# Edge aggregation of a two-layer graph network: edge weights and row numbers read from PSUM, time features as a maximum on DVE

**Trace summary.** One profiled execution on the slowest core, in us unless ns is written; L12 is line 12 of the kernel. 1 busy time (PEld: TensorE's weight loads), 2 busy tenths in 40 slices (PEclk: granted clock), 3 DMA queues, 4 the chain that ended last, 5 costly groups with the idle time before them and its releaser, 6 DMA issues. The chain is left out here.

```text
span 2609.8 us, 39367 instructions
## 1 busy us (share of the span) xinstructions
PE 2051.2 (79%) x11659; PEld 1644.0 (63%) x11660; DVE 1177.2 (45%) x2293; ACT 629.6 (24%) x1947; POOL 1264.0 (48%) x1244
## 2 busy tenths in 40 slices
PE   0277688803999999998369999993989789999991
PEld 0153367602766666665269999992556778888880
DVE  9711211102766666666742222223855534444433
ACT  0020033201322222222313333332634111111110
POOL 1777777776777777775303333332312033333330
PEclk9985599955999999999559999997989599999996
DMA  6121111112222222223151111115500401111115
GB/s 224 20 37 26 26 26 26 26 23 60 48 55 47 54 47 54 47 55 24 39 165 35 36 37 36 37 33 154 152 7 7 129 29 32 32 32 32 33 32 151
DMA packets 166914, 141.28 MB, mean 54 GB/s; under 512 B 82543, under 2 KB 144594, under 8 KB 166739
## 3 DMA queue, kind: packets, MB, share of 16 engines
q1 hardware_dynamic: 122203, 84.69, 11.8%
q0 software_dynamic: 38144, 51.97, 8.4%
q10 hardware_dynamic: 6520, 4.05, 0.5%
HBM read 100.61 MB, written 40.01 MB: 54 GB/s over the span
## 5 line engine op out<-in xcount | busy, mean ns | idle before, releaser
L797 POOL DMA_INDIRECT D_hg<-table,D_pay x440 | 465.4, 1058 | 139.4 <-issue 133.2
L459 POOL DMA_INDIRECT slots<-A_pay,A_ids x416 | 411.5, 989 | 146.1 <-issue 121.7
L1350 POOL DMA_INDIRECT ys<-E_y,M_place x112 | 149.1, 1331 | 548.6 <-DVE E_y L1555 291.1
L881 PE MATMUL bank<-D_val,D_hot 128*125 128x325 f32 x880 | 280.2, 441 | 2.1 <-DVE D_val L832 2.1
L1509 PEld LDWEIGHTS bank<-E_xT,E_w 128*128 128x128 f32 x2240 | 256.0, 193 | 17.9 <-issue 17.9
L1509 PE MATMUL bank<-E_xT,E_w 128*128 128x128 f32 x2240 | 266.4, 279 | 0.0
L842 DVE TENSOR_TENSOR G_agg<-G_agg,bank 125x325 f32 x440 | 216.0, 491 | 47.3 <-DVE G_agg L842 20.9
L1342 POOL DMA_INDIRECT E_xt<-xn_rows,M_token x112 | 146.4, 1307 | 181.5 <-SPq L113 145.6
L1396 PEld LDWEIGHTS bank<-E_xT,E_w 128*128 128x128 f32 x1792 | 210.1, 193 | 2.8
L1396 PE MATMUL bank<-E_xT,E_w 128*128 128x128 f32 x1792 | 210.3, 276 | 0.0
L1409 PE MATMUL bank<-M_w_out,E_hT 128*128 x896 | 202.8, 379 | 0.8 <-DVE E_y L1431 0.8
(11 more groups left out here) (335 smaller groups left out, 3248.4 us busy)
## 6 DMA issues: line engine op xcount, KB each, us to landing
W_w_in<-in_L_ffn_w_T SPq DMA_DIRECT2D x32, 341.0 KB
W_w_in<-in_L_ffn_W_T SPq DMA_DIRECT2D x16, 512.0 KB
M_w_out<-in_L_ffn_W_T SPq DMA_DIRECT2D x8, 1024.0 KB
slots<-A_fill SPq DMA_DIRECT2D x8, 935.0 KB
D_pay<-slots SPq DMA_DIRECT2D x110, 68.0 KB, 1.9
D_hg<-table,D_pay POOLq DMA_INDIRECT x440, 2.4
slots<-A_pay,A_ids POOLq DMA_INDIRECT x416
A_pay<-in_edge_attr SPq DMA_DIRECT2D x16, 400.0 KB
```

Of the source, the lines that this page charges most:

```text
L459: gp.indirect_dma_start(g["slots"], bass.IndirectOffsetOnAxis(ap=ids[0:lanes, b, u:u + 1], axis=0), pay[0:lanes, b, u, :], None).then_inc( ...
L797: gp.indirect_dma_start(hg[:, b, j, :], None, g["table"], bass.IndirectOffsetOnAxis(ap=pay[:, b, j, AT + 1:PAY].bitcast(I32), axis=0)).the ...
L881: pe.matmul(bank[4 + j][0:P, 0:VW], hot[:, b % VR, j, :], val[:, b % VR, j, :], start=True, stop=True).then_inc(s_main, 1)
L1350: gp.indirect_dma_start(g["ys"], bass.IndirectOffsetOnAxis(ap=place[:, t:t + 1], axis=0), y[:, t % 2, :], None).then_inc(s_st[t % 2], 16)
```

**Old kernel.**

| What | Before |
|---|---|
| median of three runs | 2617.84 us |
| profiled execution: time, span | 2611.51 us, 2609.8 us |
| busy over the span: PE, DVE, ACT, POOL | 2051.2, 1177.2, 629.6, 1264.0 us |
| gathers L797 (POOL): instructions, busy, mean | 440, 465.4 us, 1058 ns |
| idle time of POOL before the gathers, "issue" | 133.2 us |
| last sum of stage D, L842, starts at | 1236.6 us |
| 800 to 900 us, inside stage D: busy PE, DVE, ACT, POOL | 93.08, 70.05, 29.23, 77.45 us |
| granted TensorE clock from 800 to 900 us | 1.00 |
| values L832 (DVE, 1024 elements), mean | 1222 ns |
| one-hot L826 (DVE, 500 elements), mean | 673 ns |
| first logits sum L815 (DVE, 16 elements), mean | 175 ns |
| bias matmul L907 (PE, x220): busy | 77.4 us |
| bias add of stage F, L1013 (POOL, x5): busy | 19.33 us |
| last statistics of stage F, L997 (DVE), end | 1281.36 us |

**Task.**

```python
# first layer, per edge (src -> dst), 4 heads, features x of 64
e = exp(leaky_relu(el[src] + er[dst], 0.2))
rowsum = segment_sum(e, src)
out = [segment_sum(e[:, h:h+1] * x[dst], src) / max(rowsum, EPS)[:, h] ...]   # h = 0..3, as later written
out = elu(out + b)
...
# second layer, per edge, attributes of 32
time_feat = relu(edge_attr @ W_time.T + b_time)          # 64 wide
sums = segment_sum(time_feat, src)
counts = segment_sum(1, src)
node_time_feat = sums / max(counts, 1)[:, None]
```

**Patch.** In stage D the row numbers are copied to PSUM once, and the one-hot comparison L826 reads them there. ScalarE writes the exponential twice, once to PSUM, where the multiplication L832 reads it, and once to `val` for the sum. The matmul that added the bias of the time features is gone; z is kept without bias, and VectorE computes max(z, -bias) in place of ScalarE's ReLU. Since relu(z + bias) = max(z, -bias) + bias, stage F adds count x bias with two GpSimd instructions over 125 x 1600 elements. The `el` result moves from bank 3 to bank 2, and its semaphore is merged with that of the features. Semaphore names are cut from the diff.

```diff
@@ -753,24 +753,29 @@
         attr = st.sb("attr", [128, 2, G * AT])
         attrT = st.sb("attrT", [128, 2, 128])
         wt = st.sb("wt", [128, G, HD])
-        bt = st.sb("bt", [1, G, HD])
+        bt = st.sb("bt", [128, HD])
         z = st.sb("z", [128, 2, G, NH])
         val = st.sb("val", [128, VR, G, VW])
...
+        el_ps = bank[2][:, G * HD:G * HD + G * NH]
+        row_ps = bank[3][:, 256:256 + P]
+
+        def w_ps(p):
+            return bank[3][:, p * G * NH:(p + 1) * G * NH].rearrange("p (j h) -> p j h", j=G)
...
         @block.sync
         def _(sp):
+            sp.dma_start(bt[:, :], a["L1_gnn_b_time"].unsqueeze(0).broadcast_to([128, HD])).then_inc(s_bt, 16)
             sp.wait_ge(s_zero, 1)
             for j in range(G):
                 sp.dma_start(wt[AT * j:AT * j + AT, j, :], a["L1_gnn_W_time_T"]).then_inc(s_w, 16)
-                sp.dma_start(bt[:, j, :], a["L1_gnn_b_time"].unsqueeze(0)).then_inc(s_w, 16)
 
             def load(q, r, b):
                 wait_count(sp, s_val, q - RING + 1)
@@ -787,7 +792,7 @@
         @block.gpsimd
         def _(gp):
             gp.iota(row_no[:, :], [[1, P]], base=0, channel_multiplier=0,
-                    allow_small_or_imprecise_dtypes=True).then_inc(s_start, 1)
+                    allow_small_or_imprecise_dtypes=True).then_inc(s_rows, 1)
 
             def fetch(q, r, b):
                 wait_count(gp, s_val, q - RING + 1)
@@ -807,12 +812,17 @@
             v.memset(wt[:, :, :], 0.0).then_inc(s_zero, 1)
             v.memset(val[:, :, :, O_C:O_C + 1], 1.0).then_inc(s_start, 1)
             v.memset(agg[:, :, :], 0.0).then_inc(s_start, 1)
+            v.wait_ge(s_rows, 1)
+            v.tensor_copy(row_ps, row_no[:, :]).then_inc(s_start, 1)
+            v.wait_ge(s_bt, 16)
+            v.tensor_scalar(bt[:, :], bt[:, :], -1.0, None, ALU.mult).then_inc(s_neg, 1)
+            v.wait_ge(s_neg, 1)
             v.wait_ge(s_start, 3)
 
             def logits(q, r, b):
                 v.wait_ge(s_hg[b], r * (16 * G) + 16 * G)
-                v.wait_ge(s_el, q + 1)
-                v.tensor_tensor(z[:, b % 2, :, :], bank[3][:, 0:G * NH].rearrange("p (j h) -> p j h", j=G),
+                v.wait_ge(s_time, q + 1)
+                v.tensor_tensor(z[:, b % 2, :, :], el_ps.rearrange("p (j h) -> p j h", j=G),
                                 hg[:, b, :, HD:TAB], ALU.add).then_inc(s_z0, 1)
 
             def leaky_relu(q, b):
@@ -823,7 +833,7 @@
             def make_hot(q, r, b):
 
                 v.wait_ge(s_pay[b], r * 16 + 16)
-                v.tensor_tensor(hot[:, b % VR, :, :], row_no[:, :].unsqueeze(1).broadcast_to([128, G, P]),
+                v.tensor_tensor(hot[:, b % VR, :, :], row_ps.unsqueeze(1).broadcast_to([128, G, P]),
                                 pay[:, b, :, AT:AT + 1].broadcast_to([128, G, P]), ALU.is_equal).then_inc(s_hot, 1)
 
             def values(q, b):
@@ -831,7 +841,7 @@
                 v.wait_ge(s_w_exp, q + 1)
                 v.tensor_tensor(val[:, p, :, 0:O_W].rearrange("p j (h f) -> p j h f", h=NH),
                                 hg[:, b, :, 0:HD].unsqueeze(2).broadcast_to([128, G, NH, HD]),
-                                val[:, p, :, O_W:O_T].unsqueeze(3).broadcast_to([128, G, NH, HD]),
+                                w_ps(b % 2).unsqueeze(3).broadcast_to([128, G, NH, HD]),
                                 ALU.mult).then_inc(s_val, 1)
 
             def add(q, window, j):
@@ -841,6 +851,11 @@
                 wait_count(v, s_agg, q * G + j)
                 v.tensor_tensor(tile_of(agg, window[j]), tile_of(agg, window[j]), bank[4 + j][0:P, 0:VW],
                                 ALU.add).then_inc(s_agg, 1)
+
+            def time_features(q, b):
+                v.wait_ge(s_time, q + 1)
+                v.tensor_tensor(val[:, b % VR, :, O_T:O_C], bank[2][:, 0:G * HD].rearrange("p (j f) -> p j f", j=G),
+                                bt[:, :].unsqueeze(1).broadcast_to([128, G, HD]), ALU.max).then_inc(s_relu, 1)
 
             windows = [None]
 
@@ -862,6 +877,7 @@
                 if sums:
                     add(s - 2, window, 1)
                 if last:
+                    time_features(s - 1, last_b)
                     values(s - 1, last_b)
                 if sums:
                     add(s - 2, window, 2)
@@ -870,11 +886,12 @@
 
         @block.tensor
         def _(pe):
-            pe.wait_ge(s_w, 32 * G)
+            pe.wait_ge(s_w, 16 * G)
 
             def sum_slots(q, b, tiles):
                 if tiles[0] == 0:
                     pe.wait_ge(s_val, q + 1)
+                    pe.wait_ge(s_w_val, q + 1)
                     pe.wait_ge(s_relu, q + 1)
                 for j in tiles:
                     wait_count(pe, s_agg, (q - 1) * G + j + 1)
@@ -894,19 +911,17 @@
 
             def el_of_slots(q, b, window):
                 wait_count(pe, s_z0, q)
+                wait_count(pe, s_relu, q)
                 pe.wait_ge(s_hotT, q + 1)
                 for j in range(G):
-                    mm = pe.matmul(bank[3][:, j * NH:(j + 1) * NH], hotT[:, b % 2, j, :], tile_of(g["el"], window[j]),
+                    pe.matmul(el_ps[:, j * NH:(j + 1) * NH], hotT[:, b % 2, j, :], tile_of(g["el"], window[j]),
                                    start=True, stop=True)
-                mm.then_inc(s_el, 1)
 
             def features(q, b):
 
-                wait_count(pe, s_relu, q)
                 pe.wait_ge(s_at, q + 1)
-                pe.matmul(bank[2][:, 0:G * HD], g["ones"][0:1, :], bt[:, :, :].rearrange("p j f -> p (j f)"), start=True, stop=False)
                 pe.matmul(bank[2][:, 0:G * HD], attrT[:, b % 2, :], wt[:, :, :].rearrange("p j f -> p (j f)"),
-                          start=False, stop=True).then_inc(s_time, 1)
+                          start=True, stop=True).then_inc(s_time, 1)
 
             windows = [None]
 
@@ -936,15 +951,13 @@
                     act.copy(attr[:, p, :].rearrange("p (j f) -> p j f", j=G), pay[:, b, :, 0:AT]).then_inc(s_attr, 1)
                 if inside(s - 1, NG):
                     act.wait_ge(s_z, s)
-                    act.activation(val[:, (b - 1) % VR, :, O_W:O_T], z[:, 1 - p, :, :], ACT.Exp).then_inc(s_w_exp, 1)
+                    act.activation(w_ps(1 - p), z[:, 1 - p, :, :], ACT.Exp).then_inc(s_w_exp, 1)
+                    act.activation(val[:, (b - 1) % VR, :, O_W:O_T], z[:, 1 - p, :, :], ACT.Exp).then_inc(s_w_val, 1)
                 if inside(s, NG):
                     act.wait_ge(s_hotT_ps, s + 1)
                     act.copy(hotT[:, p, :, :], bank[0][0:P, :].rearrange("p (j s) -> p j s", j=G)).then_inc(s_hotT, 1)
                     act.wait_ge(s_at_ps, s + 1)
                     act.copy(attrT[:, p, :], bank[1][:, 0:128]).then_inc(s_at, 1)
-                    act.wait_ge(s_time, s + 1)
-                    act.activation(val[:, b % VR, :, O_T:O_C], bank[2][:, 0:G * HD].rearrange("p (j f) -> p j f", j=G),
-                                   ACT.Relu).then_inc(s_relu, 1)
             over_rounds(act, step, ROUNDS, RING, REST + 1)
 
 
@@ -958,8 +971,10 @@
         bias = st.sb("bias", [P, HD])
         low = st.sb("low", [P, T, NH * HD])
         one_less = st.sb("one_less", [P, 1])
-        s_b, s_den, s_o, s_ob, s_exp, s_less, s_x, s_const = (st.sem(n) for n in (
-            "bias", "den", "o", "o_bias", "exp", "x_less_1", "x", "const"))
+        bt = st.sb("bt", [P, HD])
+        extra = st.sb("extra", [P, T, HD])
+        s_b, s_bt, s_den, s_o, s_ob, s_exp, s_less, s_x, s_const, s_extra = (st.sem(n) for n in (
+            "bias", "time_bias", "den", "o", "o_bias", "exp", "x_less_1", "x", "const", "extra"))
         block = st.block()
 
         def heads(t):
@@ -968,6 +983,7 @@
         @block.sync
         def _(sp):
             sp.dma_start(bias[:, :], a["L0_gnn_b"].unsqueeze(0).broadcast_to([P, HD])).then_inc(s_b, 16)
+            sp.dma_start(bt[:, :], a["L1_gnn_b_time"].unsqueeze(0).broadcast_to([P, HD])).then_inc(s_bt, 16)
 
         @block.vector
         def _(v):
@@ -1012,12 +1028,17 @@
                 gp.wait_ge(s_o, c + 1)
                 gp.tensor_tensor(heads(t), heads(t), bias[:, :].unsqueeze(1).unsqueeze(1).broadcast_to([P, CH, NH, HD]),
                                  ALU.add).then_inc(s_ob, 1)
+            gp.wait_ge(s_bt, 16)
+            gp.tensor_tensor(extra[:, :, :], bt[:, :].unsqueeze(1).broadcast_to([P, T, HD]),
+                             agg[:, :, O_C:VW].broadcast_to([P, T, HD]), ALU.mult).then_inc(s_extra, 1)
+            gp.wait_ge(s_extra, 1)
+            gp.tensor_tensor(g["time"][:, :, 0:HD], agg[:, :, O_T:O_C], extra[:, :, :], ALU.add)
 
         @block.scalar
         def _(act):
             act.wait_ge(s_const, 1)
 
-            act.copy(g["time"][:, :, :], agg[:, :, O_T:VW])
+            act.copy(g["time"][:, :, HD:HD + 1], agg[:, :, O_C:VW])
             for c in range(T // CH):
                 t = slice(c * CH, (c + 1) * CH)
```

(14 more changed lines are left out.)

**After the run.** New time over old: 0.9819, so faster.

The changed kernel takes 2571.11 us (median of 4 runs, 2568.87 to 2572.31) against 2618.02 us: 0.9819 of the time before, 95% interval 0.9805 to 0.9833, or 46.9 us less. The forecast was 2577 us, range 2566 to 2594.

A forecast was written before the change was run, and what follows sets the result against it. The prediction took GpSimd's gathers to bound stage D; from 2617.8 us it took 50 us for shorter gathers, then added 3 us for waits and 6 us for stage F: 2577 us, range 2566 to 2594.

The forecast's parts named there:

- GpSimd sets the pace: Stage D: GpSimd's 440 gathers, 598 us from first to last start, bound the stage, with almost nothing but issue between them.
- every gather would take 0.94 + 0.30 us: Stage D: with GpSimd freed, 440 x 1.245 = 548 us in place of 598, minus 50 us; a group every 4.98 us.
- VectorE could take the time features without becoming the limit: Stage D: max(z, -bias) adds an estimated 0.42 us a group to VectorE, about 4.6 us, under the 4.98 us group.
- The 4.2 us busy a group: Stage D: the forecast's figure for VectorE's busy time in a group before max(z, -bias) is added.
- close: Stage D: VectorE's forecast 4.6 us a group was said to be under the 4.98 us group time, but close.
- 3 us off the gain for waits: Stage D: an allowance for waits that adds 3 us to the forecast time.
- Stage F was to lose 6 us: Stage F: two more GpSimd instructions of 1600 elements should delay VectorE's two-input ones by 3 us each, plus 6 us.
- The sum: Whole kernel: 2617.8 - 50 + 3 + 6 = 2577 us.
- it counted the comparison with the row numbers and the multiplication alike: Stage D: long gathers start inside either instruction, 1.38 us in L832 and 1.36 us in L826; one input of each moves to PSUM.

**Why the prediction was right.**

The main cause: in stage D GpSimd sets the pace by issuing 440 gathers, and a gather that started while VectorE multiplied two operands from SBUF (1024 elements, 1.22 us) was held until that instruction ended. Of the 50.2 us by which gathers were longer than the undisturbed 0.944 us, 47.1 us are those of the 102 gathers that started inside this multiplication. The change reads the weights from PSUM, and the mean gather fell from 1058 to 944 ns, the time from the first to the last one from 598.3 to 548.2 us. It is shown by undoing it: with the weights alone read from SBUF again, and everything else of the change in place, the kernel took 2646.3 us, slower than before (2621.4 us beside it), with 1118 ns a gather.

The Trainium skill, "SBUF — State Buffer", section "Who interferes with whom", says that a VectorE instruction with two SBUF inputs contends with a GpSimd instruction that reads SBUF, and that one with at most one SBUF input, outside the 2-port perf modes, does not. The traces agree: a gather reads from SBUF which rows it is to fetch (`D_pay` in its record), and gathers that started inside the multiplication took up to 2.00 us with both of its inputs in SBUF (1.27, 1.72 and 1.82 us in the stretches shown), and 0.94 to 0.95 us with one in PSUM (all 106 of the changed kernel).

Point by point:

- That GpSimd sets the pace, and that every gather would take 0.94 + 0.30 us: right. 440 x 1.245 = 548 us was forecast for the gathers, 548.2 us was measured, 50 us less than before, as the forecast had it.
- That VectorE could take the time features without becoming the limit: right. The new instruction max(z, -bias) took 0.42 us, as estimated. Each group comes every 5.0 us, and VectorE still waits 57.1 us for rows. The 4.2 us busy a group that the forecast gave VectorE were a sum of records that overlap; between 800 and 900 us VectorE was busy 70.05 us before the change and 82.15 us after, about 3.7 and 4.1 us a group, so the room was larger than "close".
- The forecast took 3 us off the gain for waits. This term was mis-sized: it should have been nothing. From the last gather to the start of the last sum it took 14.8 us in place of 14.1, and the first gather started 0.6 us earlier: together 0.1 us.
- Stage F was to lose 6 us to two more GpSimd instructions: right. It lost 5.7 us, by two VectorE instructions that took 4.20 and 4.49 us in place of 1.47 and 1.49.
- The sum was 2577 us, 2571.1 us was measured. The 3 us of waits are half of the difference. In the profiled spans the change is 43.4 us (50.1 less in the gathers, 5.7 more in stage F, and about 1 us elsewhere), in the medians 46.9 us, within the interval of 0.9805 to 0.9833 (43.7 to 51.1 us); what lies between the two is scatter, as the profiled execution of the kernel before was 6.5 us under the median and that of the changed kernel 2.2 us. So the forecast's sum missed by 2.4 us in the profiles and by 5.9 us in the medians.
- What the forecast did not separate: it counted the comparison with the row numbers and the multiplication alike. Before the change the comparison held 9 gathers and made up 3.1 of the 50.2 us. With the row numbers alone back in SBUF the kernel took 2575.0 us, not to be told from 2571.1; ten gathers were held, and their starts span 3.4 us more. The comparison mostly starts just after a gather and ends before the next. Six of the nine gathers that it held before the change come before 700 us, in the first groups (1.36 us for one).
- The second half of the change, the time features on VectorE and the bias at the end, is not where the gain comes from. With both PSUM operands but the old bias matmul, and ScalarE's ReLU moved behind its exponentials, the kernel took 2565.8 us, 0.9797 of before, against 0.9819 for the change. Where the ReLU stayed ahead of the logits, which then had to wait for it because both read one bank, the kernel took 2592.8 us. So putting the features on VectorE is one way to keep that bank's two readers in order, and it buys room on TensorE (87.62 us busy in 100, against 100.00 with the bias matmul and the late ReLU). Without the PSUM operands it made the kernel 25.6 us slower than before, as it moved the multiplication to where it holds a gather longer (1.72 us in place of 1.27) and stage F was longer by its two instructions. That rules out the loss of the bias matmul and of the ReLU as the cause of the gain.

**What to carry to other kernels.**

Where GpSimd issues indirect DMAs without a pause, look at the longest of them beside VectorE's timeline: the ones that start inside a VectorE instruction with two SBUF inputs are held until it ends, and a small second operand that another engine can write to PSUM as well frees them. What such an instruction costs is set by whether a gather starts inside it, and by how much of it is then left; its length alone does not tell: put back into SBUF, the operand of the 0.67 us comparison cost 3.4 us in the gathers and that of the 1.22 us multiplication 76.6 us, and a shift of the multiplication by 0.44 us against the gathers made the held one 0.45 us longer. Before moving an operand into a PSUM bank in use, list every engine that reads that bank in the loop; the new order among them (here 27 us) can eat half of the gain.

**What the runs showed of the hardware that was not expected.**

A held gather ends a fixed time after the VectorE instruction that held it: 0.82 us behind the multiplication with both operands back in SBUF (800.73 + 1.72 against 800.41 + 1.22), 0.81 us with the weights alone back (796.12 + 1.82 against 795.91 + 1.22), and before the change 0.82 us behind the comparison (667.44 + 1.36 against 667.31 + 0.67). An undisturbed gather takes 0.94 us, so once it is free, a held one needs an estimated 0.12 us (0.94 - 0.82) less than its whole time.

Which of the two engines waits depends on a few hundredths of a microsecond. A gather already under way is not lengthened: before the change, the gather at 801.76 ran when the multiplication started at 802.24, and 47 gathers that started only 0.01 to 0.12 us ahead of the multiplication or the comparison took 0.94 or 0.95 us all the same. Nine gathers started 0.00 to 0.03 us behind one of the two. They too took 0.94 or 0.95 us, and there it was VectorE's instruction that became longer, by 0.03 to 0.06 us. From the timeline of the kernel before:

```profile
655.30 1.28 DVE L832 TENSOR_TENSOR D_val<-D_hg,D_val 128x1024 f32<-128x1024 f32 x1
...
655.33 0.94 POOL L797 DMA_INDIRECT D_hg<-table,D_pay  x1 [0.30 <-issue]
```

The multiplication took 1.28 us in place of 1.22. With both operands back in SBUF, gathers that started 0.03 to 0.05 us behind the multiplication were held for all of it (1.98 to 2.00 us). In the changed kernel gathers with such starts took 0.94 or 0.95 us and left the multiplication at 1.21 us.

A short instruction holds nothing that counts: the leaky ReLU L820 of the kernel before (16 elements, 0.17 us) takes both inputs from SBUF as well, and the 56 gathers that started inside it took at most 0.96 us. What a gather does in its first moments, and why a held one then needs less than its whole time, the runs do not show.
